# Four chained cross-attention layers: a third bank for transposed scores in the last layer, a third slot of probabilities, identity products, and a new order

## What was changed

In the last layer transposed scores rotate over three PSUM banks, the third being `FB[:, 1]`; from there on projections use `FB[:, 0]` alone. In layers 0 and 3 probabilities rotate over three slots. The third slot in layer 0 lies partly where the second buffer of `moments` was, so units 0 to 3 share one `moments` buffer, and the loads into it wait for the unit before. The clearing of the second key stack is cut into four parts and all clearing comes later in the list. Ten groups of four products of the identity with itself are added at the start: four groups before the first projection, two after the first two projections, four more before the first scores. The query mask is loaded at other places in the list, and nearly all places in `PLAN` and `EVENTS` are new.

```diff
+DEEP = (0, 3,)
 PLAN = {
-    3: dict(at=144.5333, lead=11.1336, rows=2.1768, attend=[5.63, 7.44], ...),
+    3: dict(at=178.7869, lead=11.0532, rows=2.1473, attend=[5.6504, 7.796], ..., late=0),
...
 EVENTS = [
-    (-86.4325, "stacks", 0), (-18.5543, "J", 0, "K"), (-17.0827, "J", 0, "Q"), (-14.4043, "norm_mask", 0), (-9.5762, "stacks", 1),
-    (8.565, "J", 1, "K"), (17.4452, "J", 1, "Q"),
-    (98.1287, "J", 3, "K"), (114.8023, "J", 3, "Q"), (120.1889, "stack", 3, "Q"), (130.1715, "stack", 3, "K"),
+    (-76.252, "warm", 1), (-65.0973, "warm", 0), (-64.1714, "warm", 2), (-53.9681, "warm", 3),
+    (-68.7505, "norm_mask", 0), (-37.6309, "stacks", 0),
+    (-14.8653, "J", 0, "K"), (-14.6821, "J", 0, "Q"), (-8.41, "warm", 5), (-7.2079, "warm", 4),
+    (30.7337, "warm", 6), (31.1269, "zero_stack", 0), (33.0574, "warm", 7), (38.0142, "J", 1, "K"),
+    (40.1947, "warm", 8), (47.3014, "warm", 9), (51.5151, "J", 1, "Q"),
+    (148.2047, "J", 3, "K"), (149.1743, "J", 3, "Q"), (158.4648, "stack", 3, "K"), (160.3, "stack", 3, "Q"),
...
+    for key, n in banks.items():
+        bank = min((0, 1, 2) if key[0] != "fc" and key[1] > FF_AFTER else (0, 1), key=lambda b: latest.get(b, -1))
+        tile_bank[n], tile_after[n] = bank, latest.get(bank)
+        latest[bank] = n
...
+    for (u, s), n in steps.items():
+        slot = min((0, 1, 2) if UNITS[u][0].name in DEEP else (0, 1), key=lambda x: latest.get(x, -1))
...
+    def probs(u, s, c):
+        slot = step_slot[steps[u, s]]
+        return PR[:, slot, c, :] if slot < 2 else PR_SPARE[u > FF_AFTER][c // 2][:, c % 2, :]
+    def ab_bank(n):
+        return FB[:, 1, :] if tile_bank[n] == 2 else AB[:, tile_bank[n], :]
...
+            def do_warm():
+                pe.wait_ge(identr_done, 1)
+                for _ in range(4):
+                    pe.matmul(OB[:, 0, :], IDR[:, :], IDR[:, :].unsqueeze(1).to_broadcast([P, 4, P]), start=True, stop=True)
...
             def do_gather(u, q):
-                if q == 0 and u > 1:
-                    sp.wait_ge(y_ready, {2: 1, 3: 3}[u])
+                if q == 0:
+                    wait(sp, y_ready, u)
```

More of the change, by code:

```diff
@@ L103 @@
 PLAN = {
[L104 to L113, removed]
+    0: dict(at=77.1501, lead=10.5819, rows=2.3861, attend=[5.2834, 6.7782], normal=[3.9185, 8.4405, 8.7683], late=0),
@@ new lines @@
+    1: dict(at=111.7417, lead=10.2978, rows=0.2217, attend=[3.9501, 6.1033], normal=[2.6235, 3.6855, 4.345], late=1.8448),
+    2: dict(at=144.6298, lead=9.9927, rows=1.1798, attend=[5.726, 5.727], normal=[2.095, 5.5228, 6.5264], late=0),
+    3: dict(at=178.7869, lead=11.0532, rows=2.1473, attend=[5.6504, 7.796], normal=[3.2152, 4.0867, 5.5867], late=0),
+    4: dict(at=212.6871, lead=6.0408, rows=0.995, attend=[5.9141, 5.9151], normal=[3.9094, 4.3908, 5.0535]),
+    5: dict(at=382.7467, lead=7.9987, rows=2.2256, attend=[5.5474, 5.6433], normal=[2.9587, 3.5144, 5.5759]),
@@ new lines @@
+    6: dict(at=404.9877, lead=6.2163, rows=1.5919, attend=[8.7105, 8.7115], normal=[9.3013, 9.563, 11.1439]),
+    7: dict(at=447.1505, lead=6.3404, rows=0.4525, attend=[3.9026, 5.4241], normal=[2.0138, 3.0891, 3.9224]),
+    8: dict(at=638.4558, lead=6.7246, rows=1.568, attend=[6.8553, 6.8563], normal=[5.2095, 6.2332, 6.7245], halve=2.0705, fill=(1, 3), late=0),
+    9: dict(at=670.4727, lead=6.7405, rows=1.6771, attend=[6.3566, 6.7049], normal=[5.0701, 5.6281, 7.0622], halve=4.0619, fill=(1, 3), late=0),
@@ L114 @@
 }
 EVENTS = [
-    (-100.6135, "WL", "w0"), (-86.8343, "ctx_load", 0), (-86.4325, "stacks", 0), (-86.3486, "x", 0), (-84.6081, "WS", "w0", 1),
-    (-69.7494, "mask_load", 0), (-61.2718, "split_ctx", 0), (-50.34, "onehot", 0, 0), (-39.7993, "onehot", 0, 2), (-39.5811, "onehot", 0, 3),
[3 rows of a table removed]
-    (2.7683, "store_rest", "K"), (3.4809, "store_rest", "Q"), (3.8139, "stack", 0, "K"), (4.1391, "stack", 0, "Q"), (6.2239, "ones", 1),
-    (7.4511, "onehot", 1, 1), (8.565, "J", 1, "K"), (8.8294, "onehot", 1, 2), (11.5129, "onehot", 1, 3), (17.4452, "J", 1, "Q"),
@@ L125 @@
[L125 to L128, removed]
[6 rows of a table removed]
@@ L135 @@
-    (132.8791, "norm_sum", 1, 0), (134.2336, "J", 4, "CT0"), (135.5329, "norm_sum", 1, 1), (139.531, "norm_sum", 1, 2),
[6 rows of a table removed]
-    (167.9973, "ln_stats", 5), (171.0085, "stack", 4, "K1"), (178.2992, "stack", 4, "Q1"), (180.3043, "mask", 5), (180.3497, "ln_apply", 5),
[17 rows of a table removed]
-    (368.4647, "ln_stats", 7), (368.5814, "stack", 6, "Q1"), (368.7664, "ctx_load", 6), (369.2901, "WL", "v3"), (369.869, "ln_apply", 7),
[16 rows of a table removed]
-    (442.5698, "gelu", 0, 4), (443.3385, "fc", 0, 4), (444.2868, "proj", 2, 0), (444.6326, "gelu", 0, 3), (448.6006, "FL", 1, 4),
[7 rows of a table removed]
@@ L201 @@
-    (492.9867, "ff_out", 0), (495.5617, "proj", 13, 0), (495.6766, "proj", 14, 0), (495.8954, "proj", 15, 0), (496.0801, "gelu", 0, 15),
-    (496.0838, "fc", 1, 12), (496.6621, "proj", 10, 1), (496.781, "J", 8, "XT0"), (497.2357, "J", 8, "XT1"), (498.0369, "proj", 11, 1),
-    (499.4348, "gelu", 1, 12), (500.0012, "fc", 1, 13), (500.1326, "gelu", 1, 13), (500.6965, "J", 8, "Q0"), (501.1347, "J", 8, "Q1"),
-    (501.4023, "gelu", 1, 14), (501.4226, "fc", 1, 14), (501.4977, "stack", 8, "Q0"), (501.612, "gelu", 1, 15), (501.9013, "proj", 12, 1),
@@ L205 @@
-    (502.647, "fc", 1, 15), (502.9122, "proj", 13, 1), (504.9316, "mask", 9), (508.9415, "proj", 14, 1), (512.9259, "proj", 15, 1),
[7 rows of a table removed]
-    (735.7469, "last_apply", 1, 0), (789.3354, "last_apply", 1, 1),
+    (-115.9189, "WL", "w0"), (-115.7036, "ctx_load", 0), (-95.3444, "WS", "w0", 1), (-92.3457, "x", 0), (-76.252, "warm", 1),
+    (-69.04, "consts", 0), (-68.7505, "norm_mask", 0), (-65.0973, "warm", 0), (-64.1714, "warm", 2), (-60.4598, "split_ctx", 0),
+    (-58.4497, "mask_load", 0), (-53.9681, "warm", 3), (-38.0291, "onehot", 0, 2), (-37.6309, "stacks", 0), (-28.0703, "onehot", 0, 3),
@@ new lines @@
+    (-21.8275, "onehot", 0, 1), (-21.6885, "WS", "w0", 0), (-21.5254, "split_x", 0), (-17.7458, "onehot", 0, 0), (-14.8653, "J", 0, "K"),
+    (-14.6821, "J", 0, "Q"), (-14.0899, "norm0", 0), (-12.5737, "onehot", 1, 0), (-8.41, "warm", 5), (-8.0209, "WS", "w0", 2),
+    (-7.2079, "warm", 4), (19.0579, "onehot", 1, 3), (30.3083, "store_rest", "Q"), (30.4839, "store_rest", "K"), (30.7337, "warm", 6),
+    (31.1269, "zero_stack", 0), (31.1346, "first_stack", "K"), (31.3041, "first_stack", "Q"), (31.3541, "mask", 0),
@@ new lines @@
+    (31.7907, "stack", 0, "K"), (32.3848, "J", 0, "V"), (33.0574, "warm", 7), (35.0046, "ones", 1), (35.3037, "onehot", 1, 2),
+    (36.3214, "zero_stack", 1), (38.0142, "J", 1, "K"), (40.1947, "warm", 8), (40.4831, "onehot", 1, 1), (41.0556, "zero_stack", 3),
+    (44.8808, "norm_sum", 0, 0), (47.3014, "warm", 9), (47.386, "stack", 0, "Q"), (51.5151, "J", 1, "Q"), (65.1645, "norm_sum", 0, 1),
+    (65.301, "zero_stack", 2), (66.0094, "norm_sum", 0, 2), (67.8124, "WL", "k1"), (72.2208, "x", 1), (83.2022, "stack", 1, "Q"),
@@ new lines @@
+    (85.934, "ctx_load", 1), (89.9568, "stack", 1, "K"), (93.6306, "WS", "k1", 1), (94.4509, "WL", "v1"), (96.1793, "mask", 1),
+    (97.6742, "J", 1, "V"), (100.8935, "split_ctx", 1), (101.5551, "consts", 1), (102.4394, "tanh"), (102.9175, "ones", 2),
+    (103.0429, "ctx_load", 2), (103.222, "norm_sum", 0, 3), (105.0503, "WS", "k1", 3), (106.9797, "norm_sum", 0, 4), (107.0408, "split_x", 1),
[8 rows of a table added]
+    (176.7465, "norm_sum", 1, 3), (178.8554, "norm_sum", 1, 4), (179.0109, "ctx_load", 3), (179.9353, "WS", "q1", 1),
@@ new lines @@
+    (181.1512, "J", 4, "XT1"), (182.1305, "J", 4, "XT0"), (183.9335, "norm0", 3), (184.037, "P", 4, "K0"), (184.9001, "J", 4, "K0"),
+    (186.1258, "WS", "q1", 3), (189.6472, "P", 4, "K1"), (190.0767, "var", 2), (190.2811, "J", 4, "K1"), (191.2522, "stack", 4, "K1"),
+    (191.2973, "stack", 4, "K0"), (191.623, "ln_stats", 5), (192.1816, "ln_apply", 5), (193.13, "root", 2), (193.5228, "P", 4, "Q0"),
[20 rows of a table added]
+    (407.2204, "WL", "o2"), (408.5739, "ln_stats", 7), (410.5883, "ln_apply", 7), (411.1473, "stack", 7, "K0"), (411.2742, "mask", 7),
[18 rows of a table added]
@@ new lines @@
+    (505.0181, "proj", 3, 0), (505.4902, "FS", 0, 6), (505.7634, "proj", 4, 0), (505.9978, "proj", 0, 1), (506.1864, "FS", 1, 5),
[4 rows of a table added]
+    (516.2275, "fc", 1, 5), (516.2562, "FL", 0, 9), (516.3155, "gelu", 0, 7), (516.3578, "gelu", 0, 8), (516.3946, "proj", 5, 0),
[8 rows of a table added]
+    (526.024, "fc", 0, 11), (526.0357, "gelu", 1, 7), (526.7037, "proj", 9, 0), (526.8273, "fc", 1, 8), (527.4015, "proj", 6, 1),
+    (527.7012, "gelu", 0, 11), (527.9403, "proj", 10, 0), (528.0141, "proj", 7, 1), (529.3558, "FS", 0, 13), (530.8429, "FS", 0, 14),
[4 rows of a table added]
@@ new lines @@
+    (540.1966, "FS", 1, 14), (544.9925, "gelu", 1, 10), (547.79, "fc", 0, 15), (550.3368, "proj", 11, 0), (550.8642, "proj", 12, 0),
```

(143 more changed lines are left out.)

8 lines of the change are left out of this document (removed), and 141 rows, old and new, of the table EVENTS.

## What the kernel has to compute

```python
x = L0(x, ctx)   # 16 heads of 16 channels over 512 tokens; softmax; mean and std of the values:
                 # out = (instance_norm(x) * std + mean) * mask
x = L1(x, ctx)   # 16 heads x 32, layer norm on ctx, x + tanh(gate) * attention @ Wo.T
x = L2(x, ctx)   # 16 heads x 32, layer norm on x, + feed-forward 512 -> 2048 -> 512 with gelu
x = L3(x, ctx)   # 32 query heads x 16 over 8 key heads, additive 256x256 mask, layer norm at the end
# attention everywhere: softmax(q k^T * scale + mask) @ v, all in float32
```

## Where the time went without the edit

| | |
|---|---|
| median of 3 runs | 622.03 us (620.85 to 627.45) |
| profiled execution | 624.33 us |
| its span on the slowest core (core 2) | 622.5 us |
| spans of the eight cores | 611.5 to 622.5 us |
| TensorE matmul busy on that core | 566.5 us (91%) |
| VectorE, ScalarE, GpSimd busy | 342.1, 367.1, 289.7 us |
| chain of waits | TensorE 69%, ScalarE 10%, GpSimd 6%, DMA 4%, VectorE 4% |

### Profiler output for the unedited kernel

How to read it: one execution, slowest core, us unless ns; L and a number is a source line. 1 busy time by engine, 2 the same in 40 slices (tenths; PEclk the granted TensorE clock), 3 DMA queues, 4 the chain that set the end, 5 groups by cost and what they waited for, 6 DMA issues and landing times.

```text
span 622.5 us, 12100 instructions; the slowest of 8 cores (611.5 to 622.5 us)
## 1 busy us (share of the span) xinstructions
PE 566.5 (91%) x4600; PEld 433.7 (70%) x4600; DVE 342.1 (55%) x816; ACT 367.1 (59%) x677; POOL 289.7 (47%) x267
## 2 busy tenths in 40 slices
PE   1789999999799999899999989999999979999995
PEld 1655656565477667678888766799898967777763
DVE  5266577676373464235456377633323256676775
ACT  4455565577575757737645826765453547776670
POOL 6140444157035405699321772543934135684443
PEclk9769999999799999899998999999999999999998
DMA  4488226117211653596745674242430142510001
GB/s 127 91 231 225 45 75 145 52 21 175 66 50 71 166 126 103 187 244 200 200 136 170 166 197 140 85 154 84 147 109 26 64 106 104 147 23 3 1 17 52
DMA packets 36938, 70.51 MB, mean 113 GB/s; under 512 B 6940, under 2 KB 8816, under 8 KB 35600
## 3 DMA queue, kind: packets, MB, share of 16 engines
q1 hardware_dynamic: 34720, 57.94, 34.4%
q10 hardware_dynamic: 2160, 11.80, 5.6%
HBM read 51.22 MB, written 16.25 MB: 108 GB/s over the span
## 4 chain that ended last, share of the span: by engine, by line
PE 69%; ACT 10%; POOL 6%; DMA 4%; DVE 4%; issue 3%; SPq 3%; DVEq 0%; ACTq 0%; POOLq 0%
PE jobs L292 19%; PE attended L724 14%; PE scores_t L691 9%; PE scores L645 8%; PE scores_t L292 7%; PE attended L292 4%; PE scores L292 4%; ACT probs L906 3%; PE scores_t L686 2%; PE scores_t L664 2%; DVE minus_max L1132 2%; DMA key_stack<-bounce 2%; ACT query_stack L933 1%; SPq L1672 1%; POOL x_split L1412 1%
## 5 line engine op out<-in xcount | busy, mean ns | idle before, releaser
L906 ACT ACTIVATE probs<-scores_t 128x512 f32<-128x512 f32 x256 | 146.5, 598 | 95.5 <-PE scores_t L691 92.0
L1132 DVE TENSOR_REDUCE minus_max<-scores 128x1 fp32r<-128x512 f32 (+1 forms) x192 | 126.8, 686 | 94.4 <-PE scores L645 94.0
L645 PE MATMUL scores<-key_stack,query_stack 97*128 97x512 f32 (+2 forms) x384 | 111.8, 351 | 9.7 <-DMA key_stack<-bounce 5.1
L691 PE MATMUL scores_t<-query_stack,key_stack 101*128 101x256 f32 (+1 forms) x512 | 111.2, 303 | 7.2 <-ACT probs L906 3.9
L691 PEld LDWEIGHTS scores_t<-query_stack,key_stack 101*128 101x128 f32 (+1 forms) x512 | 88.7, 195 | 38.6 <-ACT probs L906 12.3
L645 PEld LDWEIGHTS scores<-key_stack,query_stack 97*128 97x128 f32 (+1 forms) x384 | 65.4, 194 | 33.7 <-DVE minus_max L1132 16.4
L724 PE MATMUL attended<-probs,values 128*32 128x256 f32 x1024 | 68.8, 386 | 3.1 <-ACT probs L906 2.4
L1122 DVE CUSTOM_DVE_ANT_0 scores<-scores,mask_clamped 128x256 f32<-128x256 f32 x128 | 51.3, 451 | 29.5 <-PE scores L645 29.1
L933 ACT ACTIVATE query_stack<-scores_t 5x512 fp32r<-5x512 f32 (+2 forms) x48 | 35.2, 733 | 34.0 <-PE scores_t L664 33.3
L1412 POOL TENSOR_TENSOR natural<-natural 128x512 fp32r<-128x512 f32 (+1 forms) x26 | 32.8, 1262 | 47.4 <-ACT natural L972 30.4
L1427 POOL TENSOR_TENSOR probs_halved<-probs 128x512 f32<-128x512 f32 x32 | 40.8, 1284 | 30.1 <-PE attended L724 18.7
(11 more groups left out here) (186 smaller groups left out, 1013.0 us busy)
## 6 DMA issues: line engine op xcount, KB each, us to landing
bounce<-natural SPq DMA_DIRECT2D x26, 512.0 KB, 3.3
query_stack<-bounce SPq DMA_DIRECT2D x45, 256.0 KB, 4.9
key_stack<-bounce SPq DMA_DIRECT2D x24, 256.0 KB, 4.7
ff_chunk_raw<-w_fc SPq DMA_DIRECT2D x16, 256.0 KB, 3.4
ff_chunk_raw<-w_proj SPq DMA_DIRECT2D x16, 256.0 KB, 3.1
key_stack<-bounce SPq DMA_DIRECT2D x18, 128.0 KB, 4.7
ctx_raw<-ctx SPq DMA_DIRECT2D x4, 512.0 KB, 5.4
weights_b_raw<-w_wk ACTq DMA_DIRECT2D x2, 1024.0 KB, 6.2
```

The source lines that it names most:

```text
L645: last = pe.matmul(SB[:, n % 2, i * layer.keys:(i + 1) * layer.keys], stack_q(u, depth, qt, q0 + i * P, P), keys, start=True, stop=True)
L691: last = pe.matmul(bank[:, kk * TOK:(kk + 1) * TOK], KS[0:layer.depth, par, blk, (k % 2) * P:(k % 2 + 1) * P], stack_q(u, layer.depth, qt, ...
L906: act.activation(PR[:, steps[u, s] % 2, j, :], AB[:, v % 2, :], ACT.Exp, scale=layer.scale).then_inc(act_done, 1)
L1132: dve.tensor_reduce(dst, src, AX.X, ALU.max, negate=True).then_inc(maxima_done, 1)
```

## Measured

Change in run time: -1.2%.

Over 20 runs of each kernel the median is 616.09 us after (lowest 612.43) against 624.88 us before; the ratio is 0.9876, 95% interval 0.985 to 0.9902. Ratio and interval are of the undisturbed runs alone (after: 15 of the 20, median 615.61 us), since in the others some cores took longer at a lower clock. The profiled execution took 620.03 us, with core spans of 607.0 to 618.2 us (before 611.5 to 622.5).

The account below looks back on a forecast made before the run. The prediction took TensorE to bound the kernel, 566.5 of 622.5 us busy. Its terms, 4 + 5 + 1.5 = 10.5 us off, less 1.5 us for new small stalls, gave 9 us, so 613 us; range 603 to 624 us.

Parts of the forecast that it names:

- start: Before and during the first projections, to 45 us: identity products bring the clock up beforehand, taking 4 us off.
- key stack: Layer 0, fourth unit: earlier stack load removes most of TensorE's 5.1 us wait, 4 us, plus 1 us with the clock.
- last layer: Last layer: third bank and third slot of probabilities can remove waits for ScalarE of 1.5 and 1.1 us; 1.5 us taken.
- new stalls: No place named: new small stalls that a new order brings, 1.5 us lost.
- Third slot as part of that gain: Last layer: third slot of probabilities counted together with the third bank in the 1.5 us taken off.
- Shared moments buffer and third slot in layer 0: Layer 0's third slot and the single moments buffer: taken as zero.

## Review

### Why the prediction came out as it did

The forecast was 613 us, faster; measured were 616.1 us against 624.9, a ratio of 0.9876 (0.985 to 0.9902). Direction and range held, but the terms of the sum did not: start and key stack were too large, last layer and new stalls too small. That they offset each other so well is luck. ("Median core" is below the median of the eight cores, "stretch" the last layer from its first masked maximum to the end.)

The main cause of the measured gain is the third PSUM bank for transposed scores in the last layer, together with the new order there. The stretch took 117.7 us before and 110.6 us after. With two banks again in the changed kernel it took 117.4 us (kernel 620.5 us, ratio 0.9924), and with the bank but only two slots of probabilities 110.9 us (614.95 us, ratio 0.9877). Over the whole kernel the median core took 616.2 us before, 609.0 us after and 614.8 us with two banks again. The time is that of the slowest core, and some of its gain has another source: with bank and slot both undone and the new order kept, the ratio was still 0.9929 (0.9907 to 0.9951), although the median core was at 615.8 us. Where the slowest core gained this was not taken apart.

- *Last layer: waits of TensorE's products for ScalarE, 1.5 us forecast.* Mechanism right, size off: 7.1 us. The sum took only the waits in which TensorE's products had stood idle for ScalarE (1.5 and 1.1 us). It left out the waits of the weight loads for ScalarE, which fell from 8.5 to 3.0 us on one core, and the time hidden in busy time: in the last unit nearly the same products were busy 54.02 us before and 51.12 us after, and 52.99 us with two banks in the new order. By the code, with two banks, a bank had to be emptied by the exponential, filled with the mask by ScalarE and only then added to; with the third bank the weight loads' wait for the filled bank fell from 3.9 to 0.4 us, and it was 5.9 us with two banks in the new order. The Trainium skill (Perfetto Trace Analysis, the note at its opening) calls matmul busy time a bad metric for how close a kernel is to roofline, because matmuls are pipelined. The trace agrees in so far as busy time here fell from 54.02 to 51.12 us for nearly the same products.
- *The bank needs the order.* Bank and slot in the old order cut the stretch by 2.6 us only (115.1 us), the new order without them by 0.4 us, all together by 7.1 us. Which places in the list matter was not tried.
- *Third slot as part of that gain.* Worth nothing measurable in the last layer (ratio 0.9877 without it, 0.9876 with it).
- *Start: the identity products bring up the clock, 4 us forecast.* The first half held: the first six products took 1.63 us with them and 2.90 us without. The second failed: the next projection waited 1.70 us for its input. In a kernel with the tanh (see below) moved back, the time was 611.52 us with the identity products and 609.98 us without any, ratios 0.9772 (0.9747 to 0.9796) and 0.9793 (0.9739 to 0.9847). With and without them the second unit ends at about 120.2 us in the median core; in the old order it ended at 123.2 and 121.8 us in two traces, so 1.6 to 3 us come from the rest of the new order. The forecast read speed of TensorE as time where the start is set by loads and splits.
- *Wait for the key stack of the fourth unit, 5 us forecast.* The stall of 5.1 us stood on one core of eight, the profiled one; the others waited 0 to 0.7 us. It was no accident of one execution: with bank and slot in the old order it stood on two cores (4.9 and 5.5 us, and layer 0's second half took 101.4 and 101.9 us there, on the others about 95 us). As the slowest core is what counts, the term bears on the time, but not on the median core. The forecast counted the places between the key stack's load and the scores, 9 in place of 3. But the new order loads the query stack behind the key stack, and the scores need both. On two cores of the changed kernel's profile the last load of the query stack took 11.7 and 12.9 us, TensorE stood 2.1 and 3.1 us until it landed, and the second half of layer 0 took 100.1 and 99.8 us against 95.2 to 95.6 us on the others. These were the two slowest cores of that execution (618.2 and 616.0 us). So the stall became shorter and moved to another load; how much of the 5 us came off the time was not taken apart.
- *New small stalls, 1.5 us forecast.* One of them alone cost 3 to 6.5 us. The tanh of a gate that layer 1 alone needs was put right behind the issue of its constants' loads, and ScalarE stood there for 2.9 to 6.4 us on each core, with the exponentials behind it. TensorE stood up to 4.9 us and then ran at the lower clock (0.57 over 8 us on one core). With the tanh alone moved 10 places back the kernel took 611.5 us, ratio 0.9772 (0.9747 to 0.9796): 6.5 us by the ratios, 4.1 us by the medians (615.61 and 611.52 us), 3.2 us on the median core. The lists of the two kernels show it: the tanh stands 0.9 places after the issue of the loads, and stood 5.4 places after it before. The Trainium skill (TensorE: Matmul & The Clock Gate, "Architectural detail: the array is 16× 32×32, not 1× 128×128") says that ScalarE's queue is strictly first in, first out. By that rule, the trace agrees: an exponential whose products had ended at 69.3 us started at 73.82 us, behind the tanh that had waited 6.4 us and started at 73.00 us.
- *Shared moments buffer and third slot in layer 0, zero forecast.* Not taken apart. With the tanh moved, layer 0 ends at 215.6 us in the median core, earlier than before (218.1 us), so whatever they cost is less than what the rest of the new order gained.

### What to carry to other kernels

When a new order is given, look for each instruction that waits on a load and now stands right behind its issue: on an engine that also feeds the bottleneck, one such place costs what is left of the load's latency (up to 6.4 us here), and a fall of the clock behind it. Where a step needs two loads, count the places of the later one in both orders. Price another PSUM bank by the waits of the weight loads and by the length of the products, not by the idle time of the products alone. Look a stall of the profiled core up on the other cores before counting it, and count a higher clock only where the next input is already there.

### What the runs showed of the hardware

16 products of the identity from 2.3 us on brought TensorE to full speed ahead of the first projection, at 9.58 us: its products of 512 columns then started 246 ns apart, and 454 ns apart without them. The granted clock in the profile's rows reads 1.00 at the start in both cases (from 13 to 19 us in the kernel before, with 12 products in 5.39 us), so at the start of a trace the length of a product tells the level and the record of the clock doesn't. Later the two agree: on one core the clock was 0.57 over the 8 us in which TensorE had stood idle, and two products of 256 columns took 0.79 us right behind the idle time and 0.40 to 0.50 us ahead of it.

A load that was just in time on most cores was late on a few. The last load of the fourth unit's key stack took 6.2 to 7.7 us on 13 of 16 cores in the old order and 10.4 to 10.8 us on three. On these three alone, the load of the next weights (1024 KB) had been issued 0.2 to 0.5 us ahead of it and not 0.8 to 1.4 us behind it; no run held the two apart.
